# Ids replicated by DMA, picks split between two engines, and setup moved amid the lookups

## The edit

The low 16 bits of the ids of the small tables are laid out on the host by round and loaded by ScalarE's DMA queue, each round's row broadcast to all partitions. ScalarE turns them with Abs and a bias into a distance from the middle of the table, which takes one value for a row of either half; the lower half of each small table is laid out in reverse. PE no longer spreads ids. ScalarE copies the lower half of each looked-up pair into the embeddings, and DVE overwrites it by a predicated copy where the id is in the upper half. The table parts are shared between ScalarE and DVE. Dense inputs and their weights come replicated three times and are split as f32r (one subtraction each) in place of six bf16 parts. The memset of M's tile goes to GpSimd. M, its copies, the weight split, and the turn and spreading of the first tile's embeddings move into rounds 5 to 14. The constants are loaded in two pieces.

```diff
-W_ROUND = NR - 4
-CUT_ROUND = W_ROUND - 2
-DENSE_ROUND = W_ROUND
+CUT_ROUND, DENSE_ROUND, W_ROUND, W1_ROUND = 5, 6, 6, 13
+M_ROUND, MC_ROUND, E_ROUND = W_ROUND + 3, W_ROUND + 5, 12
+NRAW = 4
...
-    rows = {n: np.add.outer(float(n) * np.arange(P), np.arange(n)).astype(np.float32) for n in set(CHUNKS_OF)}
+    rows = {n: np.add.outer(float(n) * np.arange(P), np.arange(n)).astype(np.float32) + 0.5 for n in set(CHUNKS_OF)}
+    middle = np.broadcast_to(np.array([-(ROWS * 2 * n - 1) / 2 for n in (4, 5)], np.float32), (P, 2))
...
+            sp.dma_start(const[:, 0:n_early], consts[:, 0:n_early]).then_inc(const_loaded, 16)
...
+            nc.gpsimd.memset(m_all[:], 0.0).then_inc(cleared, 1)
...
-            def three_parts(source, rest, part):
-                for i in range(PARTS):
-                    step(nc.vector.tensor_copy(part(i), source))
-                    if i < PARTS - 1:
-                        step(nc.vector.tensor_tensor(rest(i), source, part(i), ALU.subtract))
-                        source = rest(i)
-            nc.vector.memset(m_all[:], 0.0).then_inc(cleared, 1)
-            dve.wait_ge(const_loaded, 16)
-            step(nc.vector.tensor_copy(ident_h[:], ident))
-            dve.wait_ge(ids_here, 16)
-            step(nc.vector.tensor_copy(ids_f[:], ids_all[:]))
-            bound = half_rows.unsqueeze(1).broadcast_to([P, NT * BT, TABLES])
-            step(nc.vector.tensor_tensor(in_half[:, 1], ids_f, bound, ALU.is_ge))
-            step(nc.vector.tensor_tensor(lower_rows, in_half[:, 1], bound, ALU.mult))
-            step(nc.vector.tensor_tensor(ids_h[:], ids_f, lower_rows, ALU.subtract))
-            assert done[0] == IDS_STEP
+            def find_upper():
+                dve.wait_ge(ids_here, 16)
+                step(nc.vector.tensor_copy(ids_f[:], ids_all[:]))
+                dve.wait_ge(const_loaded, 16)
+                step(nc.vector.tensor_tensor(in_upper[:], ids_f, half_rows.unsqueeze(1).broadcast_to([P, NT * BT, TABLES]), ALU.is_ge))
+                assert done[0] == MASK_STEP
+            def table_rest(group):
+                dve.wait_ge(parts_act, 2 * group + 1)
+                c = group_chunks[group]
+                step(nc.vector.tensor_tensor(small_rest[:, c], small[:, c], small_parts[:, c, 0], ALU.subtract))
+            def table_low(group):
+                dve.wait_ge(parts_act, 2 * group + 2)
+                c = group_chunks[group]
+                step(nc.vector.tensor_tensor(small_parts[:, c, 2], small_rest[:, c], small_parts[:, c, 1], ALU.subtract))
...
-                dve.wait_ge(spread_copied, r + 1)
+                dve.wait_ge(ids_cut, r + 1)
...
-            def keep_looked(r):
+            def keep_upper(r):
                 half, i = ROUNDS[r]
                 n = HB // P
-                dve.wait_ge(turned_back, r + 1)
-                nc.vector.tensor_tensor(
-                    picked[:, r % 2], shared[r % 2][:, 0].rearrange("p (c i d) -> p c i d", i=2, d=D),
-                    in_half[:, :, n * half:n * (half + 1), i].rearrange("p i c -> p c i").unsqueeze(3).broadcast_to([P, n, 2, D]),
-                    ALU.mult).then_inc(halves_picked, 1)
-                dve.wait_ge(halves_picked, r + 1)
-                nc.vector.tensor_tensor(emb[:, n * half:n * (half + 1), D * i:D * (i + 1)],
-                                        picked[:, r % 2, :, 0], picked[:, r % 2, :, 1], ALU.add).then_inc(looked_ready, 1)
+                dve.wait_ge(lower_kept, r + 1)
+                nc.vector.copy_predicated(
+                    emb[:, n * half:n * (half + 1), D * i:D * (i + 1)],
+                    in_upper[:, n * half:n * (half + 1), i:i + 1].bitcast(I32).broadcast_to([P, n, D]),
+                    shared[r % 2][:, 0].rearrange("p (c i d) -> p c i d", i=2, d=D)[:, :, 1]).then_inc(looked_ready, 1)
...
+            def dense_low():
+                dve.wait_ge(dense_high, 1)
+                rows = slice(2 * D, 3 * D)
+                step(nc.vector.tensor_tensor(dense_t[rows], dense_raw[rows], dense_t[rows].bitcast(F32), ALU.subtract))
...
-                three_parts(w1d_in[:], lambda j: w1d_rest[:, j], lambda j: w1d_part[:, j])
-                assert done[0] == W1D_STEP
                 dve.wait_ge(split_act, 1)
+                step(nc.vector.scalar_tensor_tensor(w1d[0:2 * D], w1d_raw[0:2 * D], sign[0:2 * D, 1:2],
+                                                    w1d[0:2 * D].bitcast(F32), ALU.mult, ALU.add))
+                dve.wait_ge(split_act, 2)
                 step(nc.vector.tensor_tensor(w1z_lo[:], w1z, w1z_hi[:].bitcast(F32), ALU.subtract))
...
+                if t == 0:
+                    keep_upper(NR - 2)
                 product(t, A1)
+                if t == 0:
+                    keep_upper(NR - 1)
                 if t + 1 < NT:
                     e_low(t + 1)
-                if t == 0:
-                    split_weights()
-                else:
+                if t:
...
+            find_upper()
+            table_rest(0)
+            table_low(0)
+            assert done[0] == FIRST_STEP
             one_hots(0)
-            dve.wait_ge(tables_loaded, 16)
-            split_tables(SMALL[FIRST_SPLIT:SECOND_SPLIT])
-            assert done[0] == TABLES_STEP
-            step(nc.vector.tensor_scalar(in_half[:, 0], in_half[:, 1], -1.0, 1.0, ALU.mult, ALU.add))
-            assert done[0] == HALVES_STEP
-            for r in range(1, NR):
+            table_rest(1)
+            one_hots(1)
+            table_low(1)
+            assert done[0] == SECOND_STEP
+            for r in range(2, NR):
+                if r == 3:
+                    table_rest(2)
                 one_hots(r)
-                if r >= 2:
-                    keep_looked(r - 2)
-                if r == 2:
-                    split_tables(SMALL[SECOND_SPLIT:])
-                    assert done[0] == REST_STEP
+                keep_upper(r - 2)
+                if r == 3:
+                    table_low(2)
+                    assert done[0] == THIRD_STEP
                 if r == CUT_ROUND:
                     cut_alpha()
                 if r == DENSE_ROUND:
-                    split_dense()
-            keep_looked(NR - 2)
-            keep_looked(NR - 1)
-            e_low(0)
+                    dense_low()
+                if r == W1_ROUND:
+                    split_weights()
+                if r == E_ROUND + 1:
+                    e_low(0)
...
-            def copy_spread(r):
-                act.wait_ge(spread, r + 1)
+            def fetch_ids(r):
+                if r >= NRAW:
+                    act.wait_ge(ids_cut, r - NRAW + 1)
+                act.dma_start(ids_raw[:, r % NRAW], small_ids[r:r + 1].broadcast_to([P, HB])).then_inc(ids_loaded[r % NRAW], 16)
+            def cut_ids(r):
+                act.wait_ge(ids_loaded[r % NRAW], 16 * (r // NRAW + 1))
                 if r >= NIDS:
                     act.wait_ge(hot_ready, HOTS_BEFORE[r - NIDS + 1])
-                nc.scalar.activation(ids_b[:, r % NIDS], flat(turned[r % 2]), ACT.Copy).then_inc(spread_copied, 1)
+                which = CHUNKS_OF[ROUNDS[r][1]] - 4
+                nc.scalar.activation(ids_b[:, r % NIDS], ids_raw[:, r % NRAW], ACT.Abs, bias=middle[:, which:which + 1]).then_inc(ids_cut, 1)
+            def table_high(group):
+                act.wait_ge((table_loaded, tables_loaded)[min(group, 1)], 16)
+                c = group_chunks[group]
+                nc.scalar.activation(small_parts[:, c, 0], small[:, c], ACT.Copy).then_inc(parts_act, 1)
+            def table_middle(group):
+                act.wait_ge(split, (MASK_STEP, FIRST_STEP, SECOND_STEP)[group] + 1)
+                c = group_chunks[group]
+                nc.scalar.activation(small_parts[:, c, 1], small_rest[:, c], ACT.Copy).then_inc(parts_act, 1)
+            def keep_lower(r):
+                half, i = ROUNDS[r]
+                n = HB // P
+                act.wait_ge(turned_back, r + 1)
+                nc.scalar.activation(emb[:, n * half:n * (half + 1), D * i:D * (i + 1)],
+                                     shared[r % 2][:, 0].rearrange("p (c i d) -> p c i d", i=2, d=D)[:, :, 0],
+                                     ACT.Copy).then_inc(lower_kept, 1)
...
+            for r in range(NRAW):
+                fetch_ids(r)
+            table_high(0)
+            cut_ids(0)
+            table_middle(0)
+            nc.scalar.activation(combine_b[:], const_view("combine"), ACT.Copy).then_inc(bf16_ready, 1)
+            table_high(1)
+            cut_ids(1)
+            table_middle(1)
+            cut_ids(2)
+            for r in range(NR):
+                if r == 1:
+                    table_high(2)
+                if r == 3:
+                    table_middle(2)
+                if r == W_ROUND:
+                    w_hv()
+                elif r == M_ROUND:
+                    copy_m()
+                elif r == MC_ROUND:
+                    copy_m_c()
+                elif r == E_ROUND:
```

(179 more changed lines are left out.)

77 lines of the change are left out of this document (12 added, 65 removed).

## The program it belongs to

```python
e = stack([tbl_i[ids[:, i]] for i in range(16)], axis=1)        # 2048 x 16 x 16
A = repeat(r_x0, 16, axis=1)                                    # b n h, n = 16 * 39
Bm = repeat(e, 39, axis=2).reshape(b, 16 * 39, 16)              # b n d
z = einsum('bnh,bnd,nk,khd,kd->bkh', A, Bm, alpha, w, hv)       # 2048 x 16 x 16
h = concatenate([z.reshape(b, 256), dense_ctx], axis=1)         # 2048 x 272
h = maximum(h @ W_top1 + b_top1, 0)                             # 512 wide
h = maximum(h @ W_top2 + b_top2, 0)                             # 256 wide
y = h @ W_top3                                                  # 2048 x 1
```

## Baseline

| what | before |
|---|---|
| time, median of 3 runs | 214.84 us (212.68 to 215.55) |
| profiled execution: time, span | 215.88 us, 214.1 us |
| PE busy | 185.6 us (87%) |
| DVE busy | 165.0 us (77%) |
| ScalarE busy | 82.3 us (38%) |
| GpSimd busy | 115.5 us (54%) |
| HBM read | 29.06 MB |

### Profiler output for the unedited kernel

How to read it: one execution, slowest core, us unless ns; L and a number is a source line. 1 busy time by engine, 2 the same in 40 slices (tenths; PEclk the granted TensorE clock), 3 DMA queues, 4 the chain that set the end, 5 groups by cost and what they waited for, 6 DMA issues and landing times.

```text
span 214.1 us, 4348 instructions
## 1 busy us (share of the span) xinstructions
PE 185.6 (87%) x1800; PEld 124.4 (58%) x1800; DVE 165.0 (77%) x217; ACT 82.3 (38%) x166; POOL 115.5 (54%) x116
## 2 busy tenths in 40 slices
PE   0387799999679976458799999999999999999993
PEld 0364456666345745125467676766767676767692
DVE  2599989999995426997997987987987879897030
ACT  2384547777356750102123331233323333312231
POOL 3777787778787777777777777777300000000000
PEclk9999969999889996958999999999999999999999
DMA  6999994000000000149999999999785000000000
GB/s 191 404 302 291 395 226 162 8 8 8 8 6 6 9 6 6 13 103 291 301 273 248 319 232 325 221 288 206 227 284 124 2 0 3 0 3 0 3 0 2
DMA packets 8968, 29.45 MB, mean 138 GB/s; under 512 B 3189, under 2 KB 5365, under 8 KB 5877
## 3 DMA queue, kind: packets, MB, share of 16 engines
q1 hardware_dynamic: 5328, 28.25, 45.1%
q0 software_dynamic: 3584, 0.92, 3.6%
q10 hardware_dynamic: 36, 0.01, 0.0%
HBM read 29.06 MB, written 0.01 MB: 136 GB/s over the span
## 4 chain that ended last, share of the span: by engine, by line
PE 49%; DVE 1%; ACT 0%; issue 0%
PE z_banks L869 15%; PE shared L908 11%; PE shared L898 8%; PE shared L894 2%; PE turned L851 2%; PE shared L951 2%; PE shared L918 1%; PE turned L839 1%; PE turned L940 1%; PE turned L852 1%; PE turned L855 1%; DVE ring L467 1%; PE turned L856 1%; PE turned L928 0%; DVE h L528 0%; ACT alpha_slot L671 0%
## 5 line engine op out<-in xcount | busy, mean ns | idle before, releaser
L352 POOL DMA_INDIRECT emb<-in_tbl,ids_all x112 | 115.3, 1029 | 36.5 <-issue 33.8
L467 DVE TENSOR_TENSOR ring<-ring,turned 128x2048 f32<-128x2048 f32 x40 | 89.3, 2282 | 6.9 <-issue 4.1
L869 PE MATMUL z_banks<-ring,m_all 128*32 128x256 f32 x640 | 44.6, 397 | 7.6 <-DVE ring L467 7.6
L735 PE MATMUL z_banks<-ring,small_parts 125*96 125x512 bf16 x164 | 45.8, 402 | 4.6 <-DVE ring L397 4.6
L397 DVE TENSOR_SCALAR ring<-ring,const 125x1024 bf16<-125x1024 f16 x82 | 35.4, 491 | 5.3 <-PE z_banks L735 4.4
L869 PEld LDWEIGHTS z_banks<-ring,m_all 128*32 128x32 f32 x640 | 17.1, 111 | 24.4 <-DVE ring L467 9.0
L735 PEld LDWEIGHTS z_banks<-ring,small_parts 125*96 125x96 bf16 x164 | 18.8, 128 | 18.2 <-issue 5.1
L557 ACT ACTIVATE looked_t<-z_banks 96x512 bf16<-96x512 f32 x36 | 21.3, 593 | 20.2 <-PE z_banks L735 20.0
L908 PE MATMUL shared<-h,w 128*128 128x256 f32 x112 | 26.5, 381 | 0.0
L908 PEld LDWEIGHTS shared<-h,w 128*128 128x128 f32 x112 | 20.3, 190 | 3.0 <-ACT h L661 0.4
L661 ACT ACTIVATE h<-shared,vectors 128x256 f32<-128x256 f32 x28 | 11.8, 472 | 25.8 <-PE shared L898 25.8
(11 more groups left out here) (92 smaller groups left out, 196.0 us busy)
## 6 DMA issues: line engine op xcount, KB each, us to landing
ring<-in_x SPq DMA_DIRECT2D x24, 1024.0 KB, 12.4
emb<-in_tbl,ids_all POOLq DMA_INDIRECT x112
const<-in_consts SPq DMA_DIRECT2D x1, 880.5 KB, 5.0
ring<-in_small SPq DMA_DIRECT2D x1, 576.0 KB, 6.1
ring<-in_weights SPq DMA_DIRECT2D x1, 512.0 KB, 19.5
w<-in_weights SPq DMA_DIRECT2D x1, 512.0 KB
vectors<-in_vectors SPq DMA_DIRECT2D x1, 221.0 KB, 6.2
ids_all<-in_ids SPq DMA_DIRECT2D x1, 128.0 KB, 2.1
```

Source lines behind the costliest of these rows:

```text
L352: pool.indirect_dma_start(emb[:, c, D * s:D * (s + 1)], None, tables[s], bass.IndirectOffsetOnAxis(ids_all[:, c, s:s + 1], 0)).then_inc(ga ...
L467: nc.vector.tensor_tensor(product_of(t, s), x, emb_slots[s].unsqueeze(1).broadcast_to([P, HALF, TB]), ALU.mult).then_inc(prod_ready, 1)
L735: last = mm(z_ps[part][0:2 * PARTS * D, :], small_parts[:, at:at + 2].rearrange("p i j d -> p (i j d)"), hot[0:ROWS, n % NHOT, 512 * part: ...
L869: last = mm(z_ps[i][32 * q:32 * (q + 1), 0:TB], m_all[:, s, n], x[:, n], start=s == A0, stop=s == C0, tile_position=(0, 32 * q))
```

## Measured

The edit cost 9.1% of the run time.

The changed kernel took 234.81 us (median of 4 runs, 232.24 to 236.0) where the kernel before took 214.64 us beside it: a ratio of 1.0913, 95% interval 1.0782 to 1.1044. It is 9% slower, and the forecast was 196 us. The profiled execution took 232.24 us, with a span of 230.4 us, 16.3 us more than before.

A forecast was written before the change was run, and what follows sets the result against it. ScalarE was to bound the lookup rounds, with the first product at 66 us; 66 + 128 us for the rest gave 194 us. Beside a last-gather floor of 193 us, some waits made it 196 us, range 190.5 to 204.

The forecast's parts named there:

- DVE, ScalarE and PE are all nearly full in the rounds: Lookup rounds before the first tile product, at 82.82 us in the old kernel: all three engines claimed nearly full.
- the change takes work from DVE and PE: Lookup rounds: DVE loses 7.5 us of picks, about 4 of table splitting, about 2 of dense/weight splitting; PE its id spreading.
- ScalarE becomes the limit: Lookup rounds: ScalarE, with added picks, table parts and DMA issues, sums to 67 us; DVE to about 55 us.
- "a few" of waits: Lookup rounds: ScalarE's waiting, put at a few us on top of its 67 us of work.
- the first product comes at 66 us: End of the opening lookup rounds: first tile product on DVE at about 66 us, from 82.82 us before.
- my sum: ScalarE until the first product: 9 us start, 18 rounds, 15 id cuts, 14 issues, some 11 us other work: 67 us.
- The strongest way to no gain: Lookup rounds: replicated ids or ScalarE's added work stretch rounds to 4.2 us; 213 us; chances 0.03 within 2%, 0.02 slower.
- From the first product to the end, 131 us less 3: Tiles after the lookups: 131 us before, tile 0 losing about 3 us of splitting, so 128 us.
- the 3 us that I took off tile 0: Tile 0, after the first product: about 3 us less splitting.
- a floor of 193 us: Last gather issued at 151.29 + 0.94 us, about 2 us landing, then 39 us of work from tile 7's turn: 193 us.
- The 2 us of landing in that floor: End of the gathers: about 2 us for the last gather to land before the turn of tile 7.

## Afterwards

### Why the prediction was wrong

The main cause of the slowdown is that ids now come by DMA in each round and come late, because bulk loads fill the DMA engines beside them. ScalarE waited 18.9 us for them in the changed kernel, which took 234.8 us against 214.6. With all id loads in place but the bulk loads held back until the ids were in, it waited 2.2 us, the kernel took 219.6 us, and the first tile product moved from 91.5 us to 77.1. With the id loads left out after the fourth round it took 214.9 us, and the first product came at 71.9 us; that also takes 14 issues, 4.7 us, off ScalarE. The second cause is a matmul on 48 rows in each block of the first dense layer: padded by zero rows to 96, with all else as in the change, the kernel took 225.8 us. With the id loads left out and the 96 rows together it took 207.4 us, which is 3.5% faster than the kernel before; it lacks 14 loads that the lookups need, so it shows what the two causes are worth and is no kernel to use.

Point by point:

- *DVE, ScalarE and PE are all nearly full in the rounds, and the change takes work from DVE and PE.* The first half was wrong for ScalarE: in the kernel before, from 9 us to the first product, it was busy 45.1 of 73.8 us, DVE 59.6 and PE 65.3. The second half was right: DVE's busy time fell by 12.4 us and the predicated pick took 293 ns. With the bulk loads held back the first product came 5.7 us earlier than before (82.8 to 77.1 us), and without the later id loads 10.9 us earlier (71.9 us).

- *ScalarE becomes the limit, with 67 us of work and "a few" of waits, so the first product comes at 66 us.* This is the first step that failed. The work was not undersized: an id cut took 1.14 us where I had 1.0, an issue 0.33 where I had 0.43, and from 9 us to the first product ScalarE was busy 49.4 us and issued for 4.7 us in the kernel with the bulk loads held back, some 54 us where my sum had 58. The waits were mis-sized. Those for ids were 18.9 us in the change, against 2.2 us with eight bulk x loads and one weight load held back. I had counted the issue of each load on ScalarE and not its landing. A load landed in 5.6 us (median, 12.0 at most) in the change and in 3.3 us with the bulk loads held back. In each round ScalarE's cut of ids stands in program order in front of its copy of the next looked-up rows, so one late load stops DVE and PE as well. The Trainium skill, page "DMA: Bandwidth & Descriptors", section "Issuing engines are not separate DMA queues", says that DMAs issued by different engines run on the same 16 DMA engines and interleave there; the pair of 5.6 and 3.3 us agrees with it. Even with the bulk loads held back the first product came 11 us behind my figure: ScalarE also waited 11.2 us for PE's lookups, for which the sum had no term but the few us of waits.

- *The strongest way to no gain: ids beside full queues, and 213 us.* The mechanism was named and was the one that came, but it got hardly any of the chances (5% for all that is not faster). Its own price was too low as well: I let the first product slip to 84 us, and it came at 91.5. I took the queues to be full until 35 us; SyncE then issued five more x loads from 46.4 us on, and the DMA share was 1.03 and 0.93 in 50 to 70 us, where the second bout of waits lies. PE was slowed too: it ran nothing from 20 to 24 us and was granted 0.50 of its clock, its lower level (1.2 GHz), from 24 to 36 us; with no later ids to wait for it had 1.00 from 20 to 30 us and 0.83 from 30 to 40. What this alone cost was not measured.

- *From the first product to the end, 131 us less 3.* This is the second step that failed: it took 138.9 us. I took the tiles to be untouched, since the new dense term has half the rows of the old one and the same 256 columns. PE bounds the tiles, and a block of seven matmuls went from 0.83 to 1.19 us. The same block with 64 rows took 1.21 us and with 80 rows 0.94. The kernel with 64 rows had a tile period of 16.05 us like the one with 48 (16.03), and those with 80 and 96 rows had 14.90; before, with 96 rows in bf16, it was 14.68. So 1.15 us a tile comes from the rows and about 0.2 us from f32r in place of bf16. Of the 3 us that I took off tile 0, 2.1 were there (13.8 us to the first product of tile 1 in place of 15.9). Why few rows cost is told by the step alone: among neighbours of 128 rows, a matmul on 48 or 64 rows lengthens the tile by about 0.3 us (1.15 us for four), one on 80 or 96 rows does not. The Trainium skill, page "TensorEngine Tiling (Array Packing)", section "Key Properties", says that a change of tiling mode drains TensorE. If a matmul on up to 64 rows runs in another mode than its neighbours, the step between 64 and 80 rows agrees with it; the page gives no price. That PE drains, rather than stops in some other way, no run here shows.

- *The last gather, and the turn of tile 7 behind it, set a floor of 193 us.* Not reached. In the fastest kernel, the one with both edits, the turn of tile 7 stood at 166.3 us, 12 us behind the last gather. The 2 us of landing in that floor were low, if anything: in the kernel with the bulk loads held back the gathers issued from 100 us on landed 6.6 to 9.5 us after their issue.

Left open: the 3.3 us between the first product of the kernel with both edits (75.3 us) and of the one without the later id loads (71.9 us). In the former PE's granted clock was 0.50, its lower level, from 38 to 40 and from 66 to 68 us; in the latter it was 1.00 at both times, and 0.50 from 32 to 34 us. The same goes with 80 rows (0.50 from 84 to 88 us, first product at 95.5 us) and 64 rows (1.00, 91.3 us). Whether the padding brings this on is not shown: the ten executions of the kernel without the later id loads spread from 212.7 to 217.6 us by themselves. Nor was a kernel run with both the held x loads and the 96 rows, which would keep all ids.

### What to carry to other kernels

A load that replaces on-chip work in every round is priced by its landing beside the other traffic, not by its issue: look at the DMA share of the windows in which it must arrive, and at who stands behind the waiting instruction in program order. Let the small urgent loads go ahead of bulk loads that are needed later. Before a matmul is made smaller in its contracted rows, look at its neighbours: in a stream of 128-row matmuls, rows padded with zeros past 64 were cheaper than 48 real ones.

### What the runs showed of the hardware that was not expected

- A matmul on 48 or 64 rows between matmuls on 128 rows made the block of seven 1.19 to 1.21 us long; with 80 rows the same block took 0.94 us.
- ScalarE took 1142 ns for 1024 int16 elements from SBUF with Abs and a bias from a tensor, against 1014 ns for a plain copy of 1024 f32 elements from PSUM. The place is not most of it: a plain copy of 1024 f32 elements from SBUF (the high part of the weights) took 1044 ns in the changed kernel. Whether the type, Abs or the bias makes the rest, no run separates.
- Within the changed kernel an id load of 256 KB landed between 3.1 and 12.0 us after its issue.
